# Expert batches of 8, 4 and 20 token tiles instead of 8, 8 and 16

## The diff under test

Batches are given in token tiles rather than groups: 0 to 8, 8 to 12, 12 to 32. Half of the second group is now ranked with the last batch: its counts go to a buffer of their own (`cnt_last`), the ranking buffers hold 24 token tiles, and the running sums of the last batch are taken over 8 x 20 columns. The turns are 3, 2 and 6; the last batch has 47 expert tiles instead of 39, and starts at turn 5 instead of 6. 12 token tiles are gathered and summed in the loop instead of 16, and 20 come back through `yo` in five parts instead of four. The diagonals of the last four go to `w13`.

```diff
@@ -51,9 +51,11 @@
 STEP = 8
 HALF = STEP // 2
 AHEAD = 3
-BATCHES = ((0, 1), (1, 2), (2, 4))
+BATCHES = ((0, TG), (TG, TG + TS), (TG + TS, NT))
 NB = len(BATCHES)
-BT = [(end - first) * TG for first, end in BATCHES]
+BT = [end - first for first, end in BATCHES]
+RANKED = (NG - 1) * TG
+COUNTED = 1, 2, NG + 1
 BTURNS = [-(-(2 * n + E - 1) // STEP) for n in BT]
 FIRST = [sum(BTURNS[:r]) for r in range(NB)]
 TURNS = sum(BTURNS)
...
@@ -78,7 +81,7 @@
 WAIT_START, WAIT_SCORES, WAIT_SPREAD, WAIT_TURN, WAIT_LOGITS, WAIT_TILES, WAIT_SUMS, WAIT_LAST = 104, 40, 14, 8, 1, 24, 170, 48
 BIG = 3.0e38
 
-assert STEP % 2 == 0 and EARLY_TILES <= RING and ZTURNS[0] > BTURNS[0] and ZTURNS[1] < TURNS - 1
+assert STEP % 2 == 0 and EARLY_TILES <= RING and ZTURNS[0] == LAST and ZTURNS[1] < TURNS - 1
 
 
 def at_least(eng, sem, n):
...
@@ -99,7 +102,7 @@
 
 
 FRONT, N_FRONT = parts([("ftab", TS * P), ("wqkv", 3 * D), ("ident", P), ("fq", D), ("fk", D), ("fv", D)])
-BACK, N_BACK = parts([("ginv", S), ("wout", D), ("rw", E), ("tri", P), ("down", E), ("keep_small", E * TG), ("keep", E * MOST),
+BACK, N_BACK = parts([("ginv", S), ("wout", D), ("rw", E), ("tri", P), ("down", E), ("keep_small", E * TG), ("keep_half", E * TS), ("keep", E * MOST),
                       ("tile", ET * (E - 1)), ("row", LT), ("token", BT[NB - 1]), ("wo", D), ("bo", 1)])
 BIAS, N_BIAS = parts([("bqkv", 3 * D), ("bout", SEQS * D), ("pick", 3)])
 
...
@@ -211,26 +214,27 @@
         r3 = sb("r3", [P, NT])
         nm3 = sb("nm3", [P, NT])
         xn2 = sb("xn2", [P, NT, W])
-        logits = sb("logits", [P, MOST, E])
+        logits = sb("logits", [P, RANKED, E])
...
-        cnt = sb("cnt", [P, E * MOST], BF16)
+        cnt = sb("cnt", [P, E * TG], BF16)
+        cnt_last = sb("cnt_last", [P, E * BT[NB - 1]], BF16)
         inc = sb("inc", [P, E * MOST])
         pos = sb("pos", [P, E * MOST])
         pos2 = sb("pos2", [P, E * MOST])
...
@@ -259,10 +263,11 @@
         yl = fill[:].rearrange("p t w -> p (t w)")[:, 0:LT * D].rearrange("p (t d) -> p t d", d=D)
 
 
-        yab = sb("yab", [P, RING, 2, D])
+        yab = sb("yab", [P, max(RING, LATE_TILES), 2, D])
         xt = [yab[:, i * RING // 2:(i + 1) * RING // 2, :, :].rearrange("p t i d -> p (t i d)") for i in range(2)]
         w2t = w2[:].rearrange("p (e n) -> p e n", n=2 * F)[:, :, FC * D:2 * F]
-        diag = w2[:].rearrange("p (t i n) -> p t i n", i=2, n=P)
+        diags = [w[:].rearrange("p (t i n) -> p t i n", i=2, n=P) for w in (w2, w13)]
+        DT = E * F // P
         za = sb("za", [P, NT, D])
         stz = sb("stz", [P, NT, 6])
         meanz = sb("meanz", [P, NT])
...
@@ -996,7 +1001,10 @@
                                 ALU.add).then_inc(s_woutc, 1)
 
             def place(g):
-                return slice((g - 2) * TG, (g - 1) * TG) if g >= 2 else slice(0, TG)
+                return slice((g - 1) * TG, g * TG) if g >= 1 else slice(0, TG)
+
+            def batch(r):
+                return slice(0, BT[r]) if r < NB - 1 else slice(BT[1], RANKED)
 
             def y_part(g):
 
...
@@ -1202,8 +1210,17 @@
             def counts(k):
                 n = place(k)
                 top_wait(k, 11)
-                nt = BT[min(k, NB - 1)]
-                V.tensor_tensor(cnt[:, 0:E * nt].rearrange("p (e t) -> p t e", t=nt)[:, n, :], oh1[:, n, :], oh2[:, n, :],
+                if k < NB - 1:
+                    b = batch(k)
+                    V.tensor_tensor(cnt[:, 0:E * BT[k]].rearrange("p (e t) -> p t e", t=BT[k]), oh1[:, b, :], oh2[:, b, :],
+                                    ALU.add).then_inc(s_cnt, 1)
+                else:
+                    late_counts(n)
+
+            def late_counts(n):
+
+                at = slice(n.start - BT[1], n.stop - BT[1])
+                V.tensor_tensor(cnt_last[:].rearrange("p (e t) -> p t e", t=BT[NB - 1])[:, at, :], oh1[:, n, :], oh2[:, n, :],
                                 ALU.add).then_inc(s_cnt, 1)
 
             def lead_of(k):
...
@@ -1356,6 +1373,8 @@
                 x1_of(g, 7)
                 counts(g)
                 lead_of(g)
+                if g == 1:
+                    late_counts(slice(BT[1], TG))
                 q_filtered(f + 1)
                 running(g)
                 qk_product(f + 1)
...
@@ -1511,7 +1530,8 @@
             def diagonals(k):
 
                 for i, wt in enumerate((wt1, wt2)):
-                    V.tensor_scalar(diag[:, k - EARLY_TILES, i, :], ident, wt[:, k:k + 1], None, ALU.mult).then_inc(s_diag, 1)
+                    at = k - EARLY_TILES
+                    V.tensor_scalar(diags[at // DT][:, at % DT, i, :], ident, wt[:, k:k + 1], None, ALU.mult).then_inc(s_diag, 1)
 
             def late_inverted(n):
                 part = slice(*PARTS[n])
...
@@ -1581,10 +1601,8 @@
                 V.scalar_tensor_tensor(out_rows[:], first_pick[:], float(E), marks[:, :, 0], ALU.not_equal,
                                        ALU.add).then_inc(s_rows, 1)
 
-            with dve.Fori(1, ZTURNS[0]) as turn:
+            with dve.Fori(1, LAST) as turn:
                 turn_of(turn)
-            with dve.Fori(ZTURNS[0], LAST) as turn:
-                turn_of(turn, summed=(turn - ZTURNS[0]) * ZT)
             rows_of_last_batch()
             with dve.Fori(LAST, ZTURNS[1]) as turn:
                 turn_of(turn, summed=(turn - ZTURNS[0]) * ZT)
...
@@ -1648,8 +1666,8 @@
 
             def sums(r, prefix, totals):
 
-                pe.wait_ge(s_cnt, BATCHES[r][1])
-                flat = cnt[:, 0:E * BT[r]]
+                pe.wait_ge(s_cnt, COUNTED[r])
+                flat = cnt_last[:] if r == NB - 1 else cnt[:, 0:E * BT[r]]
                 T.matmul(prefix, tri[:], flat, start=True, stop=True)
                 T.matmul(totals, ones[:], flat, start=True, stop=True).then_inc(s_pfx, 1)
 
```

More of the change, by code:

```diff
@@ L64 @@
 LAST = FIRST[NB - 1]
-EARLY_TILES = BATCHES[NB - 1][0] * TG
+EARLY_TILES = BATCHES[NB - 1][0]
+LATE_TILES = NT - EARLY_TILES
 ZTURNS = BTURNS[0] + 2, BTURNS[0] + 2 + EARLY_TILES // ZT
@@ L132, in build @@
         wo, bo = back[:, BACK["wo"]], back[:, BACK["bo"]]
-        t_keep = {TG: back[:, BACK["keep_small"]], MOST: back[:, BACK["keep"]]}
+        t_keep = {TG: back[:, BACK["keep_small"]], TS: back[:, BACK["keep_half"]], MOST: back[:, BACK["keep"]]}
         j_row = back[:, BACK["tile"]]
@@ L213, in build @@
         xn2 = sb("xn2", [P, NT, W])
-        logits = sb("logits", [P, MOST, E])
[L217 to L225, removed]
+        logits = sb("logits", [P, RANKED, E])
+        m1 = sb("m1", [P, RANKED])
+        m2 = sb("m2", [P, RANKED])
+        i1 = sb("i1", [P, RANKED])
+        i2 = sb("i2", [P, RANKED])
+        eq = sb("eq", [P, RANKED, E])
+        eqd = sb("eqd", [P, RANKED, E])
+        oh1 = sb("oh1", [P, RANKED, E])
+        oh2 = sb("oh2", [P, RANKED, E])
+        rest = sb("rest", [P, RANKED, E])
         last_sums = sb("last_sums", [P, 2, E * BT[NB - 1]])
         gap = sb("gap", [P, NT])
-        lead = sb("lead", [P, MOST])
+        lead = sb("lead", [P, RANKED])
         e2 = sb("e2", [P, NT])
@@ L573, in scatter @@
             def scatter(r, t, i):
-                k = BATCHES[r][0] * TG + t
+                k = BATCHES[r][0] + t
                 pool.indirect_dma_start(
@@ L610, in _ @@
                 pool.wait_ge(s_stB, 16 * (FIRST[r] + BTURNS[r]))
-                for k in range(BATCHES[r][0] * TG, BATCHES[r][1] * TG):
+                for k in range(*BATCHES[r]):
                     gather(k, r)
@@ L799, in _ @@
             exponents(3)
-            act.wait_ge(s_gap, EARLY_TILES // TG)
+            act.wait_ge(s_gap, -(-EARLY_TILES // TG))
             nc.scalar.activation(e2[:, 0:EARLY_TILES], gap[:, 0:EARLY_TILES], ACT.Exp, scale=-1.0).then_inc(s_e2, 1)
@@ L1164, in first_marks @@
                 top_wait(NG - 1, 4)
-                V.tensor_copy(xn2[:, EARLY_TILES:NT, D + 1], i1[:, 0:BT[NB - 1]]).then_inc(s_mark1, 1)
+                V.tensor_copy(xn2[:, EARLY_TILES:NT, D + 1], i1[:, batch(NB - 1)]).then_inc(s_mark1, 1)
             def first_hot(k):
@@ L1270, in picked @@
                 rt_wait(r, 8)
-                V.tensor_tensor((pick1, pick2)[i][:, 0:nt, :], (oh1, oh2)[i][:, 0:nt, :], by_tile(slot, r), ALU.mult).then_inc(s_rt, 1)
+                V.tensor_tensor((pick1, pick2)[i][:, 0:nt, :], (oh1, oh2)[i][:, batch(r), :], by_tile(slot, r), ALU.mult).then_inc(s_rt, 1)
             def slots_of(r, i):
-                nt, first = BT[r], BATCHES[r][0] * TG
+                nt, first = BT[r], BATCHES[r][0]
                 rt_wait(r, 9 + i)
@@ L1738, in late_sums @@
                     pe.wait_ge(s_diag, 2 * (at + 1))
-                    T.matmul(pb[n][:, i * P:(i + 1) * P], diag[:, at, 0, :], yab[:, at, 0, :], start=True, stop=False)
-                    ins = T.matmul(pb[n][:, i * P:(i + 1) * P], diag[:, at, 1, :], yab[:, at, 1, :], start=False, stop=True)
```

(3 more changed lines are left out.)

## The program it belongs to

```python
# x: 8 sequences x 512 tokens x 128
x = x + layernorm(attention(layernorm(x)))   # attention: filters q, k, v in 64 frequencies, softmax over frequencies
h = layernorm(x)                             # experts: E = 8, two for each token
logits = h @ router_w
top_vals, top_idx = top_k(logits, 2)
combine = softmax(top_vals) placed at top_idx
gate = silu(h @ w1[e]); up = h @ w3[e]
x = x + layernorm(sum over e of combine[e] * ((gate * up) @ w2[e]))
```

## Where the time went without the edit

| what | value |
|---|---|
| median of 3 runs | 248.09 us (246.29 to 249.54) |
| the profiled execution's own time | 249.34 us |
| its span | 247.2 us |
| TensorE (PE) busy | 230.8 us, 93% |
| ScalarE (ACT) busy | 167.8 us, 68% |
| GpSimd (POOL) busy | 148.8 us, 60% |
| VectorE (DVE) busy | 128.0 us, 52% |
| mean granted clock | 0.963 |

### Its profile

One profiled execution on the slowest core, in us unless ns is written; L12 is line 12 of the kernel. 1 busy time (PEld: TensorE's weight loads), 2 busy tenths in 40 slices (PEclk: granted clock), 3 DMA queues, 4 the chain that ended last, 5 costly groups with the idle time before them and its releaser, 6 DMA issues.

```text
span 247.2 us, 5762 instructions
## 1 busy us (share of the span) xinstructions
PE 230.8 (93%) x1643; PEld 178.7 (72%) x1644; DVE 128.0 (52%) x524; ACT 167.8 (68%) x612; POOL 148.8 (60%) x172
## 2 busy tenths in 40 slices
PE   8899999799987999999999999999999999997491
PEld 8797879579964776677667776677766776787491
DVE  3885476939688942222222234545455522228834
ACT  5464568789599667776767767676666766778053
POOL 8731900777777777777777730177777777777000
PEclk9999779859799999999999999999999999999999
DMA  5999996111323444444444493333333331116665
GB/s 154 338 337 410 423 418 295 42 44 56 111 83 97 122 123 121 135 125 128 127 137 138 138 121 87 86 92 95 94 92 95 95 95 53 53 56 182 202 217 147
DMA packets 40872, 36.87 MB, mean 149 GB/s; under 512 B 8356, under 2 KB 37028, under 8 KB 40471
## 3 DMA queue, kind: packets, MB, share of 16 engines
q1 hardware_dynamic: 36528, 27.76, 36.8%
q0 software_dynamic: 4320, 8.89, 11.5%
q10 hardware_dynamic: 6, 0.01, 0.0%
HBM read 18.81 MB, written 17.83 MB: 148 GB/s over the span
## 4 chain that ended last, share of the span: by engine, by line
PE 75%; DVE 11%; POOL 4%; DMA 4%; issue 2%; ACT 2%; POOLq 1%; DVEq 0%; ACTq 0%
PE pair L1767 28%; PE pair L1854 15%; PE pair L1848 7%; PE pair L1749 4%; POOL yo L619 3%; PE pair L1678 3%; PE pair L1616 2%; PE pair L1721 2%; PE pair L1633 2%; DMA yab<-yo 2%; PE pair L1729 2%; PE pair L1665 2%; PE pair L1739 2%; PE pair L1740 1%; DVE x L1033 1%
## 5 line engine op out<-in xcount | busy, mean ns | idle before, releaser
L1767 PE MATMUL pair<-w,xw 128*128 x174 | 89.2, 595 | 0.3 <-ACT xw L724 0.3
L1854 PEld LDWEIGHTS pair<-w,hidt 128*128 128x128 f32 x348 | 52.3, 191 | 40.4 <-issue 40.3
L576 POOL DMA_INDIRECT xg<-xn,slots x64 | 61.8, 966 | 32.5 <-issue 16.5
L1136 DVE TENSOR_TENSOR hid<-pair,gate 128x256 f32<-128x256 f32 x87 | 36.9, 424 | 79.0 <-ACT gate L728 79.0
L728 ACT ACTIVATE gate<-pair 128x256 f32<-128x256 f32 x87 | 33.5, 385 | 31.6 <-PE pair L1767 31.3
L1854 PE MATMUL pair<-w,hidt 128*128 x348 | 53.1, 275 | 0.0
L602 POOL DMA_INDIRECT yab<-yg,slots x32 | 30.3, 946 | 24.7 <-issue 24.7
L619 POOL DMA_INDIRECT yo<-fill,out_rows x39 | 37.6, 965 | 11.9 <-issue 9.8
L1616 PE MATMUL pair<-ones 128*128 128x128 bf16 x456 | 34.9, 225 | 6.2 <-DMA yo<-fill,out_rows 3.4
L1616 PEld LDWEIGHTS pair<-ones 128*128 128x128 bf16 x456 | 31.9, 108 | 7.2 <-DMA yo<-fill,out_rows 3.6
L1848 PE MATMUL pair<-front,hid 128*128 128x128 f32 x174 | 33.4, 274 | 2.0 <-DVE hid L1136 1.7
(11 more groups left out here) (190 smaller groups left out, 317.2 us busy)
## 6 DMA issues: line engine op xcount, KB each, us to landing
xe<-xg SPq DMA_DIRECT2D x22, 256.0 KB
xg<-zero SPq DMA_DIRECT2D x6, 512.0 KB, 9.3
yg<-ye SPq DMA_DIRECT2D x12, 256.0 KB, 2.6
xg<-fill SPq DMA_DIRECT2D x1, 2600.0 KB, 20.2
w<-in_w SPq DMA_DIRECT2D x1, 2048.0 KB, 14.4
yab<-yo SPq DMA_DIRECT2D x4, 512.0 KB, 5.6
out_x<-x SPq DMA_DIRECT2D x7, 256.0 KB
x<-in_query SPq DMA_DIRECT2D x3, 512.0 KB, 8.0
```

The source lines that it names most:

```text
L576: pool.indirect_dma_start(out=xg[r], out_offset=bass.IndirectOffsetOnAxis(ap=slots[:, i, k:k + 1], axis=0), in_=xn2[:, k, 0:W if r == NB - ...
L1136: V.tensor_tensor(hid[:, k % 2, :], pb[2 + k % 2][:, F:2 * F], gate[:, k % 2, :], ALU.mult).then_inc(s_h, 1)
L1767: T.matmul(pb[2 + k % 2][:], xw[:, k % 2, :], w13[:, bass.ds(col, 2 * F)], start=True, stop=True).then_inc(s_gu, 1)
L1854: ins = T.matmul(pb[6 + k % 2][:, 0:D], hidt[:, k % 2, c * P:(c + 1) * P], w2[:, bass.ds(col + c * D, D)], start=(c == 0), stop=(c == FC - 1))
```

## Timing with the edit

Slower: a run takes 2.0% more time than it did.

The changed kernel takes 252.89 us (median of 4 runs, 252.01 to 253.76), beside 248.81 us for the kernel before on the same chip (4 runs, 246.29 to 252.22): ratio 1.0196, 95% interval 1.0143 to 1.0249, which lies across 2%. The profiled execution took 252.01 us, its span is 249.9 us, the mean granted clock (the share of its full speed at which TensorE was allowed to run) 0.972.

The account below looks back on a forecast made before the run. The gpsimd queue was taken to bind at the kernel's end and TensorE in the expert loop, at one tile every 1.63 us. Terms -4.5 + 1.8 + 4.4 + 0.4 gave about +2; expected 249.8 us, range 245.5 to 253.8.

Parts of the forecast that it names:

- the forecast rise of about 2: Whole kernel: -4.5 + 1.8 + 4.4 + 0.4 = about +2 us; within 2% given 0.74.
- gpsimd's backlog of output scatters at the end: End of kernel: eight fewer gathers and an earlier last batch remove it; its last scatter had started at 228.3 us.
- the 218 idle matmuls: After the last tile: 170 and 48 run back to back, so late sums start at 230.1 instead of 234.7, gaining 4.5.
- the loads of the result pairs: End of kernel: the pairs, loaded at 230.6 to 234.6 before, are not the next limit.
- Sums over 20 tiles instead of 16: Late sums: 16 tiles took 7.45 us; covering 20 gives 1.8 us back.
- TensorE stalls in mid loop: Expert loop: last batch's first tile there at about 141, wanted at 137; stall about 4.4 us, everything behind it moves.
- The last scatter of the rows: Ahead of the last batch: 40 scatters follow its slots, so the last starts near 131.5 and lands near 134.3.
- Marks and rows: Last batch's loads: may start only after its last scatter lands, and take an estimated 6 to 7.5 us.
- the way to a worse outcome: Mid loop: the pause lowers the granted clock for some tiles; strongest way to over 2% slower, which got 0.18.
- wider fills and counts ahead of the loop: Stage ahead of the expert loop: these cost some 0.4 us.
- its worse case of 254.5: Whole kernel: lowered clock behind the pause and a stall of 6 us, for 254.5 us.

## Review

### Why the prediction was right in its direction and short in its size

The forecast was 249.8 us, 245.5 to 253.8, most likely within 2%. Measured were 252.89 us and a ratio of 1.0196 (1.0143 to 1.0249): slower, inside the range, by more than twice the forecast rise of about 2. Whether it is slower by over 2%, to which the forecast gave 0.18, the interval leaves open. The range held both signs (245.5 to 253.8 around 248.1), so the direction was forecast only weakly.

The main cause: the last batch now starts one turn (8 tiles, 13 us) earlier in the expert loop, while its rows reach DRAM later (their last scatter starts at 128.97 us instead of 123.80), and a load of 6,144 eight-byte marks, the two words of each row that tell where its result goes, stands ahead of them in the same queue. TensorE gets the batch's first tile, tile 40, 4.14 us late, stands idle for 3.8 us, and then runs two tiles at a granted clock of 0.52 (the share of its full speed), which takes 2.65 us more. The loop grew by 6.8 us. With the marks issued behind the rows, and nothing else altered, the pause was gone, the loop took 134.5 us (before: 134.3), and the kernel was at a ratio of 0.9961 (0.9906 to 1.0017) to the kernel before. The late scatters are the other half of this cause by argument: they were as late in that kernel and cost nothing there, and no run moved them alone.

Point by point:

- That gpsimd's backlog of output scatters at the end would go, but that the 218 idle matmuls would take its place as the limit and leave 4.5 us of gain: right in part. The last scatter went from 10.8 to 1.9 us behind the last tile, and the idle matmuls ended 12.5 us behind it; but the sums waited another 1.37 us for the loads of the result pairs. Kept were 3.4 us.
- Missed there: these loads do not directly follow the last scatter, and the sums do not start 12.6 us behind the last tile, as forecast. In SyncE's program they stand behind the early output stores, which need VectorE's last early addition. They went out at 231.0, and the sums started 13.8 us behind the last tile. With the loads put ahead of those stores the wait was 12.3 us. Before the change the same order cost nothing, since the last scatter landed later still.
- Sums over 20 tiles instead of 16, forecast +1.8: measured +1.8 (12.5 to 14.4 us from their start to the end).
- TensorE stalls in mid loop, forecast 4.4 (its own times, rows at 141 for a tile due at 137, give 4.0): measured 4.14. Both parts were right. The last scatter of the rows was forecast at 131.5 and started at 128.97; counted from the first products of the loop, which were 2.5 us earlier in this trace, that is 48.3 us both times. Marks and rows took 7.0 us from the scatters' landing against the estimated 6 to 7.5.
- The step that failed: the lowered clock behind that stall stood only as the way to a worse outcome and not in the sum. It came in all three traces that have the pause unfilled, and cost 2.65 us in the changed kernel's and 1.8 and 2.4 in those of two kernels in which only the end was altered (idle stretches of 3.81, 3.92 and 4.05 us). With 68 idle matmuls in the pause the clock stayed at 1.00, and the two tiles took 1.87 and 1.63 us instead of 3.27 and 2.64. The trace before had given a reason to leave it out, an idle stretch of 3.40 us at the end with the clock at 1.00 behind it (below), and one to put it in, a slice at 0.5 ahead of the loop.
- Forecast, 0.4 us for wider fills and counts ahead of the loop: not resolved. The stage ahead of the loop ends between 80.05 and 83.17 us over eight traces, whatever the kernel.

The 48 idle matmuls behind the 3.40 us stop in the trace before (stretch, its us, busy time and count of TensorE, its weight loads, VectorE, ScalarE and gpsimd, then the granted clock, the DMA engines' share and GB/s):

```profile
230.60:233.50 2.90, 2.85 (x48) 2.68 (x48) 2.90 (x16) 0.00 (x0) 0.00 (x0) 1.00 0.49 133
```

The sum with measured terms is -3.4 + 1.8 + 4.14 + 2.65 = +5.2, beside 4.9 from the ratio (0.0196 x 248.8) and 4.1 between the medians. The forecast's own sum, +2.1 on 248.09, gives 250.2 rather than its 249.8, and its worse case of 254.5 is not added up from stated terms and lies outside its range.

The Trainium skill, in "TensorE: Matmul & The Clock Gate" (What's actually happening), says that TensorE is throttled by default and that activity releases the throttle; the trace agrees, with 0.52 behind the 3.8 us pause and 1.00 once it was filled. The Trainium skill, in "DMA: Bandwidth & Descriptors" (Why small descriptors are slow), names a fixed cost for each packet and each piece moved; the trace agrees in kind, with DMA engines about 90% busy at mostly 4 to 22 GB/s while the 48 KB of marks moved; no run here varied the size of the pieces.

### What to carry to other kernels

When work is regrouped so that a batch is used earlier, compare when its data can be there with when it is wanted, and count everything that stands ahead of it in its queue; a side load of tiny pieces belongs behind the rows that the busiest engine waits for. Price a stall of TensorE with its clock: here 4.1 us of waiting became 6.8, and 5.9 in another trace. And when a backlog is taken off the end, the waits that were hidden under it (idle matmuls, stores ahead of loads, diagonals) come up one after another: of 8.9 us less backlog only 3.4 were kept.

### What the hardware showed unexpectedly

- 6,144 pieces of 8 bytes, 48 KB, took 5.7 us to landing and the 256 KB of rows behind them were used 6.6 us after their issue; without the marks ahead the rows were used 3.0 us after theirs.
- Idle stretches of TensorE and the clock behind them: 3.40 us, 1.00; 3.81 us, 0.52; 3.92 us, one slow tile; 4.05 us, two slow tiles; 7.66 us, 0.56; filled with idle matmuls to 0.94 us, 1.00. One long stop is not the only case: in the kernel before the clock was at 0.50 from 49.4 to 53.0 us, and in the 11.4 us ahead of that TensorE stood idle for 1.8 us in all.
- Taking 70 idle matmuls from the end of the kernel before, where TensorE only waits, made it 1.3% slower (0.85 to 1.78%).
